# A gated cross-attention and ternary feed-forward block: one weight unit's ternary moves from ScalarE to VectorE, two sums from VectorE to GpSimd, and VectorE's order within a tile is changed

## The diff under test

Six things at once:

- At the start `wqk` and `ctx` of batch 0 are loaded whole, one after the other on one queue, where each was loaded in two pieces on two queues; the two projections run one after the other, where they were interleaved by piece.
- The ternary of weight unit 1 (128 x 1024 elements in each of two matrices) is made on VectorE with two comparisons for each matrix (`unit_ternary`, in tiles 0 and 2 of batch 2), where ScalarE did it with a rounding and a sign pass in batch 3.
- ScalarE's other ternary passes move: units 2 and 3 are rounded in batch 3, and unit 3 gets its sign pass just ahead of `silu(0, "11")`. `sum_abs(2, 3)` goes from tile 3 of batch 2 to tile 0 of batch 3, and the high part of T1 one tile later.
- The sums T2 and T4 of x blocks (128 x 1024, f32) are made on GpSimd, where VectorE made them.
- Within a tile VectorE takes the row maximum ahead of the second statistics, the next tile's statistics ahead of the aggregations, and `norm_x1` after everything else of that tile.
- The low part of T4 and the weight scale of the down matrix change places around the end of the loop.

```diff
+        def wait_ternary(eng, u):
+            if u == 1:
+                eng.wait_ge(s_tern1, 2)
+            else:
+                eng.wait_ge(s_tern, max(u, 1))
...
         @block.sync
-            for c in range(NC):
-                sp.dma_start(ctx_sb[:, c * ROWS:(c + 1) * ROWS], ctxT[0][:, c]).then_inc(d_ctx0[c], 16)
+            sp.dma_start(wqk[:, :, :, :], wqkT).then_inc(d_qk, 16)
+            load_ctx(0)
...
         @block.gpsimd
                     if b == 2 and i == 2:
+                        hold(pool, s_t3, 1)
+                        hold(pool, s_t1, 1)
+                        hold(pool, s_tl, t_done(0, "B11"))
+                        pool.tensor_tensor(xf_half(0, 0), t3_sb, xf_half(0, 0), ALU.add).then_inc(s_t2, 1)
+                    if b == 2 and i == 3:
                         sums_43(0)
+                    if b == 3 and i == 0:
+                        hold(pool, s_t2, 1)
+                        hold(pool, s_tl, t_done(0, "B21"))
+                        pool.tensor_tensor(xf_half(0, 1), xf_half(0, 1), xf_half(0, 0), ALU.subtract).then_inc(s_t4, 1)
+                    if b == 3 and i == 1:
+                        sum_1(1)
                     if b == 3 and i == 2:
-                        sum_1(1)
-                    if b == 3 and i == 3:
                         sum_2(1)
...
         @block.tensor
-            for c in range(NC):
-                pe.wait_ge(d_qk[c], 16)
-                pe.wait_ge(d_ctx0[c], 16)
-                for m in range(2):
...
+            pe.wait_ge(d_qk, 16)
+            project(0, 0)
+            project(0, 1)
...
         @block.scalar
-            for c in range(NC):
-                act.dma_start(wqk[:, c, :, :], wqkT[:, c]).then_inc(d_qk[c], 16)
...
                             high_t("T3", t3_sb)
+                        if i == 3:
                             act.wait_ge(s_t1, 1)
                             high_t("T1", xf_half(1, 0))
-                        if i == 3:
-                            sum_abs(2, 3)
                     if last:
                         if i == 0:
+                            sum_abs(2, 3)
                             act.wait_ge(s_t2, 1)
                             high_t("T2", xf_half(0, 0))
-                            round_unit(1)
                         if i == 1:
+                            round_unit(2)
+                        if i == 2:
+                            sign_unit(2)
                             act.wait_ge(s_t4, 1)
                             act.wait_ge(s_abs, 3 * NABS)
                             high_t("T4", xf_half(0, 1))
-                            sign_unit(1)
-                        if i == 2:
-                            round_unit(2)
                         if i == 3:
-                            sign_unit(2)
+                            round_unit(3)
...
             copy_5(0)
+            sign_unit(3)
             silu(0, "11")
...
-                if n == 0:
-                    round_unit(3)
-                if n == 1:
-                    sign_unit(3)
...
         @block.vector
+            def unit_ternary(m, u):
+                hold(dve, s_thr, 1)
+                hold(dve, s_red, 3)
+                if m > 0:
+                    hold(dve, s_tern1, m)
+                dve.tensor_scalar(t_tmp, w_unit(m, u), nthr[:, m:m + 1], None, ALU.is_lt).then_inc(s_bel, 1)
+                hold(dve, s_bel, m + 1)
+                dve.scalar_tensor_tensor(a_unit(m, u), w_unit(m, u), thr[:, m:m + 1], t_tmp,
+                                         ALU.is_gt, ALU.subtract).then_inc(s_tern1, 1)
...
                     make_x1(b, i)
-                    if last and i > 0:
-                        norm_x1(b, i - 1)
-                    mark2 = stats2(b, i)
                     if not last and i == 0:
                         row_max(b + 1, 0)
                     if not last and i < NT - 1:
                         row_max(b + 1, i + 1)
+                    mark2 = stats2(b, i)
+                    if more:
+                        mark1 = stats1(nb, ni)
                     aggregate2(b, i, mark2)
                     if more:
-                        mark1 = stats1(nb, ni)
+                        aggregate1(nb, ni, mark1)
...
-                    if more:
-                        aggregate1(nb, ni, mark1)
-                    if not last:
-                        norm_x1(b, i)
...
                     if b == 2:
                         if i == 0:
+                            unit_ternary(0, 1)
...
                         if i == 2:
+                            unit_ternary(1, 1)
+                        if i == 3:
                             low_t(0, "T3", t3_sb)
-                        if i == 3:
-                            hold(dve, s_t1, 1)
-                            hold(dve, s_tl, t_done(0, "B11"))
-                            dve.tensor_tensor(xf_half(0, 0), t3_sb, xf_half(0, 0), ALU.add).then_inc(s_t2, 1)
                     if last:
                         if i == 0:
-                            hold(dve, s_t2, 1)
-                            hold(dve, s_tl, t_done(0, "B21"))
-                            dve.tensor_tensor(xf_half(0, 1), xf_half(0, 1), xf_half(0, 0), ALU.subtract)\
-                                .then_inc(s_t4, 1)
                             low_t(0, "T1", xf_half(1, 0))
...
                         if i == 2:
-                            low_t(0, "T4", xf_half(0, 1))
-            weight_scale(2, 3, ps_pt, 3)
+                            weight_scale(2, 3, ps_pt, 3)
+                    if not (last and i == NT - 1):
+                        norm_x1(b, i)
+            low_t(0, "T4", xf_half(0, 1))
             norm_x1(NB - 1, NT - 1)
```

More of the change, by code:

```diff
@@ L55, in gated_block_kernel @@
         xb_lo = sb("xb_lo", [P, 7 * 1024], F16)
-        t_tmp = sb("t_tmp", [P, DM], BF16)[:, :]
+        t_tmp = sb("t_tmp", [P, UC], BF16)[:, :]
         t3_sb = sb("t3_sb", [P, 1024])[:, :]
@@ L99, in gated_block_kernel @@
         ps_y, ps_z = pair[1], pair[2]
-        d_bias, d_gate, d_out, d_spill = (sem(n) for n in ("d_bias", "d_gate", "d_out", "d_spill"))
-        d_qk = [sem(f"d_qk{c}") for c in range(NC)]
-        d_ctx0 = [sem(f"d_ctx0{c}") for c in range(NC)]
+        d_qk, d_bias, d_gate, d_out, d_spill = (sem(n) for n in ("d_qk", "d_bias", "d_gate", "d_out", "d_spill"))
         d_ctx = [sem(f"d_ctx{b}") for b in range(NB)]
@@ L119, in gated_block_kernel @@
         s_inv, s_round, s_tern, s_sum = (sem(n) for n in ("s_inv", "s_round", "s_tern", "s_sum"))
+        s_bel, s_tern1 = sem("s_bel"), sem("s_tern1")
         s_beld, s_td, s_dround, s_tda = (sem(n) for n in ("s_beld", "s_td", "s_dround", "s_tda"))
@@ L201, in load_ctx @@
             def load_ctx(b):
-                sp.wait_ge(s_proj, 2 * b)
+                if b > 0:
+                    sp.wait_ge(s_proj, 2 * b)
                 sp.dma_start(ctx_sb, ctxT[b].rearrange("p c r -> p (c r)")).then_inc(d_ctx[b], 16)
@@ L338, in sum_1 @@
             def sum_1(u):
-                hold(pool, s_tern, u + 1)
+                wait_ternary(pool, u)
+                pool.nop(nofuse=True)
                 pool.tensor_tensor(a_blk(u, S1), a_blk(u, A21), a_blk(u, A22), ALU.add).then_inc(s_sum, 1)
@@ L523, in product1 @@
                 if n < NU:
-                    pe.wait_ge(s_tern, n + 1)
+                    wait_ternary(pe, n)
                 if n == 0:
@@ L696, in sign_unit @@
             def sign_unit(u):
-                act.wait_ge(s_round, 2 * u + 2)
+                act.wait_ge(s_round, 2 * max(u, 1))
                 act.activation(wbf[:, :, u * 2 * UC:u * 2 * UC + UC],
@@ L1110, in ternary_down @@
                     hold(dve, s_td, e)
-                part, tmp = xt_flat[:, e * DM:(e + 1) * DM], t_tmp
+                part, tmp = xt_flat[:, e * DM:(e + 1) * DM], t_tmp[:, 0:DM]
                 dve.tensor_scalar(tmp, part, nthr[:, 2:3], None, ALU.is_lt).then_inc(s_beld, 1)
```

## What the kernel has to compute

```python
# x [4,512,512], ctx [4,512,256], Wq/Wk [128,256], W_up/W_gate [2048,512], W_down [512,2048]
def attend(h):                              # per batch
    q, k = ctx @ Wq.T + bq, ctx @ Wk.T + bk
    a = softmax(q @ k.T)                    # [512,512]
    return einsum('bln,bmn->blm', h, a)
def ternary(w):
    s = mean(|w|) + 1e-8
    return clip(round(w / s), -1, 1) * s
def ffn(h):
    up, gate = h @ ternary(W_up).T, h @ ternary(W_gate).T
    return (silu(up) * gate) @ ternary(W_down).T
x = x + tanh(g_xattn) * attend(layernorm(x))
x = x + tanh(g_ffn) * ffn(layernorm(x))
```

## Where the time went without the edit

| | |
|---|---|
| time, median of 3 runs | 423.27 us (421.14 to 423.58) |
| profiled execution, its own time | 423.27 us |
| its span | 421.4 us |
| TensorE busy | 408.2 us, 97% |
| VectorE busy | 278.2 us, 66% |
| ScalarE busy | 261.3 us, 62% |
| GpSimd busy | 93.8 us, 22% |
| mean granted clock of TensorE | 0.996 |

### Its profile

One profiled execution on the slowest core, in us unless ns is written; L12 is line 12 of the kernel. 1 busy time (PEld: TensorE's weight loads), 2 busy tenths in 40 slices (PEclk: granted clock), 3 DMA queues, 4 the chain that ended last, 5 costly groups with the idle time before them and its releaser, 6 DMA issues.

```text
span 421.4 us, 5466 instructions
## 1 busy us (share of the span) xinstructions
PE 408.2 (97%) x1748; PEld 191.1 (45%) x1748; DVE 278.2 (66%) x400; ACT 261.3 (62%) x348; POOL 93.8 (22%) x149
## 2 busy tenths in 40 slices
PE   7799999969999999999999999999999999999996
PEld 5445454534454444444444344444444444444442
DVE  0656565976878997675668998575665666575522
ACT  2586799886787768677778856645253555625200
POOL 0224244584690504040409310000000000000000
PEclk9999999998999999999999999999999999999999
DMA  7998943070410011020002000022400000000023
GB/s 255 386 415 313 365 163 126 26 273 27 131 45 2 2 48 53 0 101 0 0 2 100 2 0 2 0 107 94 171 30 0 0 2 2 0 0 2 0 76 124
DMA packets 12555, 36.26 MB, mean 86 GB/s; under 512 B 1392, under 2 KB 1648, under 8 KB 10480
## 3 DMA queue, kind: packets, MB, share of 16 engines
q1 hardware_dynamic: 12240, 35.66, 23.2%
q10 hardware_dynamic: 288, 0.26, 0.2%
HBM read 29.62 MB, written 6.29 MB: 85 GB/s over the span
## 4 chain that ended last, share of the span: by engine, by line
PE 83%; ACT 6%; DVE 5%; issue 3%; DMA 1%; POOL 0%; DVEq 0%; ACTq 0%; POOLq 0%
PE pair L587 25%; PE pair L516 22%; PE pair L518 22%; PE pair L438 9%; PE pair L408 2%; DMA sh<-in_ctxT 1%; ACT sh L670 1%; ACT xf L656 1%; DVE xf L1094 1%; PE pair L457 1%; DVE x_sb L966 1%; PE pair L446 1%; DVE small L971 1%; ACT xb_hi L705 1%; PE pair L462 1%
## 5 line engine op out<-in xcount | busy, mean ns | idle before, releaser
L516 PE MATMUL pair<-xb_hi,w_sb 128*128 128x512 f16 x448 | 169.8, 379 | 0.9 <-ACT xf L840 0.8
L518 PE MATMUL pair<-xb_lo,w_sb 128*128 128x512 f16 x448 | 169.8, 379 | 0.0
L587 PE MATMUL pair<-x_sb,sh 128*128 128x512 bf16 x512 | 113.1, 379 | 0.6 <-DVE x_sb L1130 0.6
L587 PEld LDWEIGHTS pair<-x_sb,sh 128*128 128x128 f16 x512 | 49.9, 98 | 61.5 <-DVE x_sb L1130 1.6
L814 ACT ACTIVATE xf<-xf,small 128x512 f32<-128x512 f32 x48 | 34.6, 720 | 57.6 <-DVE xf L1089 30.6
L516 PEld LDWEIGHTS pair<-xb_hi,w_sb 128*128 128x128 bf16 x448 | 43.8, 98 | 54.2 <-ACT xf L840 1.3
L518 PEld LDWEIGHTS pair<-xb_lo,w_sb 128*128 128x128 bf16 x448 | 43.8, 98 | 52.5 <-issue 0.3
L1130 DVE SCALAR_TENSOR_TENSOR x_sb<-pair,small,x_sb 128x512 f32<-128x512 f32 x56 | 41.9, 748 | 33.4 <-PE pair L587 33.1
L438 PE MATMUL pair<-sh,xt_sb 128*128 128x512 f32 x128 | 59.0, 606 | 1.5 <-ACT sh L679 1.5
L1094 DVE SCALAR_TENSOR_TENSOR xf<-xf,small 128x512 f32<-128x512 f32 x48 | 40.6, 848 | 12.0 <-ACT xf L814 12.0
L820 ACT ACTIVATE sh<-xf 128x512 f16<-128x512 f32 x48 | 29.6, 624 | 25.9 <-PE pair L587 16.4
(11 more groups left out here) (91 smaller groups left out, 435.1 us busy)
## 6 DMA issues: line engine op xcount, KB each, us to landing
w_sb<-in_wugT SPq DMA_DIRECT2D x8, 1024.0 KB, 8.9
xt_sb<-in_xT SPq DMA_DIRECT2D x16, 256.0 KB, 4.2
x_sb<-in_x SPq DMA_DIRECT2D x4, 1024.0 KB, 9.0
xf<-in_wdT SPq DMA_DIRECT2D x4, 1024.0 KB, 5.2
xt_sb<-in_wdT SPq DMA_DIRECT2D x4, 1024.0 KB, 4.7
out<-x_sb SPq DMA_DIRECT2D x16, 256.0 KB, 2.0
x_dram<-x_sb SPq DMA_DIRECT2D x8, 256.0 KB, 3.5
x_sb<-x_dram SPq DMA_DIRECT2D x2, 1024.0 KB, 5.6
```

The lines of the kernel that those rows point to most:

```text
L516: pe.matmul(dst[:, m * 512:(m + 1) * 512], w[:, o:o + P], hi[:, k * 512:(k + 1) * 512], start=start and k == 0, stop=False, skip_group_che ...
L518: last = pe.matmul(dst[:, m * 512:(m + 1) * 512], w[:, o:o + P], lo[:, k * 512:(k + 1) * 512], start=False, stop=k == 1, skip_group_check= ...
L587: ins = pe.matmul(dst, h_part(n, c, lo)[:, i * P:(i + 1) * P], t_d[:, e * DM:(e + 1) * DM], start=first and n == units[0] and r == 0 and l ...
```

## Measured

New time over old: 1.0113, so slower.

The changed kernel takes 427.71 us (median of 4 runs, 426.29 to 428.99) against 423.41 us before (median of 4 runs): ratio 1.0113, 95% interval 1.0064 to 1.0163. Its profiled execution took 426.31 us. It is slower by 1.1%, and by the interval at least by 0.6%.

The account below looks back on a forecast made before the run. TensorE, busy 97% of the span, was taken as the bound; terms of +0.7, -1.7, about -0.5, +0.3 and +0.8 us summed to about -0.4 us, giving 422.9 us, range 418.5 to 427.5.

Parts of the forecast that it names:

- The gap in batch 2: TensorE's stretch between 90 and 100 us, 3.2 us without work, ending a chain through VectorE; claimed as the idle time to win.
- the clock's 1.7 us: Two mixes just behind the idle stretch took 8.56 us against 6.9 undisturbed; shorter waits keeping the clock up would win 1.7 us.
- The 0.7 us: Batch 2: transposes wait for VectorE's tiles lengthened by the ternary and late normalisation, so mixes start about 0.7 us later.
- The loads at the start: At the start both projection operands must land whole; estimated loss 0.3 us.
- The earlier row maxima: Row maxima taken earlier on VectorE in the batch before batch 2; claimed gain about 0.5 us.
- The sign pass of unit 3: On ScalarE, this pass delays copies that product 7 needs; claimed loss 0.8 us.
- The step that failed: GpSimd takes two 128x1024 sums at some 2.5 us each, off the path, so no loss was counted.
- The way to a slower kernel: VectorE's backlog makes every transpose of batch 2 wait some 2 us, the clock falls again, and the time is 428 us.

## Review

### Why the prediction was wrong

Predicted were 422.9 us, no change, with a range from 418.5 to 427.5 us; measured were 427.71 us. The main cause lies at the start of the feed-forward part, which the prediction's sum hardly priced. There TensorE waits first for VectorE, which GpSimd holds up with a small result, then for copies of ScalarE, which VectorE holds up with its last subtraction. From the transpose of tile 13 to that of tile 15, the last of the 16 tiles of x, TensorE took 13.2 us after and 7.8 us before, 5.4 us more, while what the change won between the first mix of batch 2 and the transpose of tile 13 is 0.6 us.

- **The gap in batch 2.** The prediction had TensorE's 3.2 us of idle time near 90 us replaced by waits for a lengthened VectorE tile, with the mixes of batch 3 0.7 us later, and the clock's 1.7 us won. The mechanism held. In the profile after TensorE waits three times for VectorE there, 1.02, 0.54 and 0.89 us; from the first mix of batch 2 to that of batch 3 it takes 24.25 us instead of 24.50; and the first two mixes of batch 3 take 7.03 us instead of 8.56, since the granted clock stays at its upper level of 2.4 GHz (1.00 over these mixes, 0.83 before). That was no chance: those mixes took 7.03 us in all six profiles of the changed kernel and of its variants, and 8.56 to 9.99 us in the four of the kernel before and its variants. The 0.7 us was sized too high, by 1 us: VectorE's first three tiles of the batch took 19.9 us, where the prediction added up 21.05.
- **The loads at the start.** Predicted as 0.3 us of loss. In the kernel before, the whole loads alone took 423.42 us against 423.36, ratio 1.0001 (0.9979 to 1.0023): no loss is to be seen, though the interval is too wide to exclude 0.3 us. The first projection started at 5.16 to 5.24 us in six of the seven profiles with whole loads and at 5.82 in one, against 5.10 to 5.16 with the split ones. The profile after seemed to win 1.8 us at the first mix, because the load of context for batch 1 landed earlier. The wait for that load differs from run to run, from nothing to 1.84 us with the split loads and from nothing to 1.6 us with the whole ones.
- **The earlier row maxima.** Predicted as 0.5 us of gain in batch 1. From its first mix to that of batch 2 TensorE took 24.85 us after and 25.20 us before, 0.35 us less, and the same to 0.02 us in the variants of each. No run separates the maxima from the rest of VectorE's new order.
- **The sign pass of unit 3.** Predicted to delay the copies that product 7 needs by 0.8 us. In the profile after TensorE waited 0.20 us at that place, and in the changed kernel with `norm_x1`, the low part of T4 and the two sums put back ScalarE, done with the sign pass, still stood 1.46 us for VectorE. The pass wasn't tried by itself, so no run shows the 0.8 us.
- **The step that failed: "GpSimd takes two 128x1024 sums at some 2.5 us each, ... but off the path".** The sums are T2 and T4. The duration was right, 2.36 us each. The place was not. GpSimd makes `r2`, the scale that VectorE's `norm_x1` needs for each tile, in the same list behind T2 and T4. And the change puts `norm_x1` at the end of each tile, so that VectorE, which works its list in order, stands until `r2` is there, and only then does `make_x1` of the next tile, which frees PSUM. In batch 3, where TensorE needs 3.9 us for a tile, VectorE's last tiles grew from 4.0 and 3.2 to 6.0 and 4.7 us. Product 5, the first to use that PSUM, then waited 2.95 us. T2 and T4 are not the whole of it: GpSimd also made S1 of weight unit 1, 1.15 us, ahead of `r2` of tile 14, because the change moved it one tile earlier. With T2 and T4 back on VectorE it still stood there, and product 5 still waited 1.88 us. No run puts S1 alone back.
- **What was not priced at all: the low part of T4 behind the last tile.** ScalarE's first copy of a product waits for it, since the code asks there for all seven low parts; and the copies of the last transposes stand behind that one in ScalarE's list. (The copy itself writes the half of the buffer that held T2. T4's half is written only by a later copy. Whether a wait for six parts would do was not tried.) ScalarE stood idle for 6.77 us there. With no other change, the order of VectorE in batch 3 (`norm_x1` last and the low part of T4 last) made the kernel before slower by 0.53% (1.0030 to 1.0075): that copy waited 4.08 us, and through it the transpose of tile 14 1.61 us, while product 5 did not wait.
- **The way to a slower kernel** that the prediction named, VectorE's backlog with a second fall of the clock, 428 us, came true in its time and its sign, but not in its place, so that its number came near by luck: the transposes of batch 2 cost little, the backlog came to TensorE a batch later. The clock fell there after a wait of 2.95 us: over the eight matmuls behind it the granted clock was 0.55, near the lower level of 1.2 GHz, and that cost 1.7 us.

How the parts add was tried by taking them back. In the changed kernel the sums alone put back on VectorE gave 427.62 us, `norm_x1` alone put back 427.54 us, the low part of T4 alone 427.27 us: nothing to speak of each time, because two holds ended at nearly the same time, and what was left held TensorE. With the sums back product 5 waited 1.88 us and the transpose of tile 14 2.02 us; with `norm_x1` back product 5 did not wait, but that transpose 4.26 us; with the low part back the transpose did not wait, but product 5 3.81 us. `norm_x1` and the low part of T4 together gave 427.04 us (ratio 1.0074, 1.0041 to 1.0107), which is not clearly better than either alone, and all three 423.59 us (ratio 1.0020, 1.0000 to 1.0041). So these three make nearly all of the 1.13%. The ternary on VectorE, ScalarE's new order and the rest stayed in that last kernel, and on balance they cost from nothing to 0.4%: the stretch was still 2.0 us longer than before, and what they won ahead of it made up for a part of that. The other way round, in the kernel before, the order alone cost 0.53% and the two sums alone 0.32% (1.0010 to 1.0054); that together they cost more than their sum is not shown, since the intervals overlap.

### What to carry to other kernels

Work that is moved to an idle engine delays what stands behind it in that engine's list: look there for a small result that a busy engine waits for in order. Where one stage hands over to the next, follow every buffer to its last reader, see which operations a semaphore's count really asks for, and price each hold by when it ends; if one undone part gives nothing back, another hold may end at the same time, and only undoing both shows it. And a start that is 2 us earlier in one profile is not a gain until a run with that part alone shows it.

### What the runs showed of the hardware

VectorE and GpSimd held each other up. A 128x1024 subtraction of two SBUF tensors took 1.23 us on VectorE when GpSimd did no large operation, and 2.33 us (changed kernel) and 2.90 us (kernel before with the sums on GpSimd) beside T4 on GpSimd. T4 itself, back on VectorE in the changed kernel, took 2.17 us beside S3, a 128x512 sum on GpSimd. The other way round, the first of the two small GpSimd operations that make `r2` took 1.05 us in the changed kernel as VectorE's subtraction ran on, and 0.19 us where VectorE ran none (at 111.83). The kernel before has such a case too: 1.04 us at 110.65, beside a subtraction that began at 110.41. In the changed kernel:

```profile
104.62 2.36 POOL L388 TENSOR_TENSOR xf<-xf 128x1024 f32<-128x1024 f32 x1
107.06 1.05 POOL L342 TENSOR_SCALAR small<-small 128x1 f32<-128x1 f32 x1
108.26 0.55 POOL L343 TENSOR_TENSOR small<-small 128x1 f32<-128x1 f32 x1
...
111.83 0.19 POOL L342 TENSOR_SCALAR small<-small 128x1 f32<-128x1 f32 x1
```

The Trainium skill, page "SBUF — State Buffer", section "Who interferes with whom", says that a VectorE instruction with two SBUF inputs contends with a GpSimd instruction that reads SBUF, and that the later of the two blocks until the earlier is done. The traces agree: the subtraction of 2.33 us ends at 108.06, 1.08 us after T4's end at 106.98, which is nearly its own time again; in the kernel before with the sums on GpSimd the two ends, 108.73 and 107.65, are 1.08 us apart too. The Trainium skill, page "GPSIMD Engine Reference", section "Elementwise — side-by-side cycle accounting", has GpSimd at 1.96 times VectorE's time for an f32 sum of two tensors; here T4 took 2.36 us, and 1.23 us on VectorE in the kernel before, a ratio of 1.9.
